# Self-attention with one head per 64 rows of the array, row maxima over 1024 scores at once, and the turned output in the bank of the sums

### What does this kernel compute?

```python
def _L0_attn_ref(x, q_w1, ..., proj_w, proj_b):
    HEADS = 16
    Bx, Nx, C = x.shape                      # 2, 1024, 256
    hd = C // HEADS                          # 16
    scale = hd ** (-0.5)
    def split_heads(t):
        return t.reshape(Bx, Nx, HEADS, hd).transpose(0, 2, 1, 3)
    q = split_heads(_mlp(x, q_w1, q_b1, q_w2, q_b2))
    k = split_heads(_mlp(x, k_w1, k_b1, k_w2, k_b2))
    v = split_heads(_mlp(x, v_w1, v_b1, v_w2, v_b2))
    attn = jnp.einsum('bhqd,bhkd->bhqk', q, k) * scale
    attn = jax.nn.softmax(attn, axis=-1)
    out = jnp.einsum('bhqk,bhkd->bhqd', attn, v)
    out = out.transpose(0, 2, 1, 3).reshape(Bx, Nx, C)
    return out @ proj_w + proj_b
```

### What does the change do?

- Each head of a pair has half of the array's rows: the first at partitions 0 to 63, the second at 64 to 127. For that, q holds high, low, high and k high, high, low, so 48 rows per head (the product of the two low parts is left out), and one row of maxima instead of two. `score_rows` and `score_cols` alternate between the halves.
- VectorE takes the maximum of 1024 scores (two banks) in one instruction, negated, straight into `nm`; there are two such double banks in place of three single ones. The combining reduction over `mx` and the low part of the maxima are gone.
- The maxima are turned into a place of the ring `s1`, two rows of chunks ahead (LEAD 2) instead of three.
- The output is turned into the bank `pv` of the sums themselves, so the first `values` of the next pair waits for `normalise` (`to_done`). `values` runs at the half steps in `weigh_at`, and `prob` has six buffers instead of four.
- A pair is loaded by 12 DMAs of 16 partitions instead of 8 of 32 and one of zeros.

```diff
@@ -349,72 +349,86 @@
 def self_attention_heads(nc, glob, scr):
 
 
+
+
     NQ = N // P
     NPR = B * NH // 2
     SB = 3
-    LEAD = 3
-    PB = 4
-    KR = 4 * HD + 2
-    NLD = 16 * 9
+    LEAD = 2
+    PB = 6
+    KS = 3 * HD
+    KR = KS + 1
+    NLD = 16 * 12
+    NU = 2 * NQ
     with ExitStack() as stack:
         c = Ctx(nc, stack)
-        qs = c.sb("at_qs", [KR, SB, 2, N], F32R)
-        ks = c.sb("at_ks", [KR, SB, 2, N], F32R)
-        zero = c.sb("at_zero", [2, 2, N], F32R)
+        qs = c.sb("at_qs", [P, SB, N], F32R)
+        ks = c.sb("at_ks", [P, SB, N], F32R)
+        ones = c.sb("at_ones", [1, N], F32R)
         prob = c.sb("at_prob", [P, PB, 4, 512])
         outT = c.sb("at_outT", [P, 2, 512])
-        mx = c.sb("at_mx", [P, SB, 2 * NQ, 2])
-        nm = c.sb("at_nm", [P, 2 * NQ])
-        nmp = c.sb("at_nmp", [2 * NQ, 2, P], F32R)
+        nm = c.sb("at_nm", [P, 2, NU])
+        nmp = c.sb("at_nmp", [NU, 2, P], F32R)
         rc = c.sb("at_rc", [P, 4, 4, 1])
-        s1 = c.ps("at_s1", [P, 3, 512])
+        s1 = c.ps("at_s1", [P, 2, 1024])
         s2 = c.ps("at_s2", [P, 3, 512])
         pv = c.ps("at_pv", [P, 512])
-        turned = c.ps("at_turned", [P, 512])
         ld = c.sems(*[f"b_ld{i}" for i in range(SB)])
         mrow = c.sems(*[f"b_mrow{i}" for i in range(SB)])
-        (s1_ready, s1_done, s2_ready, p_ready, pv_ready, out_ready, to_ready, to_done, nm_ready, tm_ready,
-         nmp_ready, const_ready) = c.sems(
+        s1_ready, s1_done, s2_ready, p_ready, pv_ready, out_ready, to_ready, to_done, const_ready, one_rows = c.sems(
             "b_s1_ready", "b_s1_done", "b_s2_ready", "b_p_ready", "b_pv_ready", "b_out_ready", "b_to_ready",
-            "b_to_done", "b_nm_ready", "b_tm_ready", "b_nmp_ready", "b_const_ready")
+            "b_to_done", "b_const_ready", "b_one_rows")
         V, ATT, ident = glob["V"], glob["ATT"], glob["ident"]
-        to = turned[:].rearrange("p (c j d) -> p j c d", c=4, j=4)
-        tm = turned[0:2 * NQ, 0:P]
+        to = pv[:].rearrange("p (c j d) -> p j c d", c=4, j=4)
+
+        def first(a):
+            return (NU + 1) * a - 1 if a else 0
+
+        def place(a, u):
+
+
+            return first(a) + u + (1 if a and u >= 2 else 0)
+
+        def turned_at(a):
+            return first(a + 1) + (2 if a + 1 < NPR else 0)
 
         def ahead(i, kt):
-
-            a, ch = i + 1 + (kt + LEAD) // NQ, (kt + LEAD) % NQ
-            return (a, ch) if a < NPR else None
+            return i + 1 + (kt + LEAD) // NQ, (kt + LEAD) % NQ
+
+        def order(kt):
+
+            return [(kt, 1, 0), (kt, 1, 1), (kt, 0, 0), (kt, 0, 1)]
 
         with nc.Block() as block:
             @block.sync
             def _(sp):
                 c.clear_others(sp)
+
                 def load(i):
                     q = i % SB
-                    rows = slice(2 * i * HD, 2 * (i + 1) * HD)
-                    for part in range(2):
-                        for k in (part, part + 2):
-                            sp.dma_start(qs[k * HD:(k + 1) * HD, q].bitcast(F32),
-                                         scr["qk"][0, part, rows, :].rearrange("(h r) n -> r h n", h=2))\
-                              .then_inc(ld[q], 16)
-                        for k in (2 * part, 2 * part + 1):
-                            sp.dma_start(ks[k * HD:(k + 1) * HD, q].bitcast(F32),
-                                         scr["qk"][1, part, rows, :].rearrange("(h r) n -> r h n", h=2))\
-                              .then_inc(ld[q], 16)
-                    if i == 0:
-                        sp.wait_ge(const_ready, 1)
-                    sp.dma_start(qs[4 * HD:KR, q].bitcast(F32), zero[:].bitcast(F32)).then_inc(ld[q], 16)
+                    for h in range(2):
+                        at, r0 = 64 * h, (2 * i + h) * HD
+                        part = [[scr["qk"][br, l, r0:r0 + HD, :] for l in range(2)] for br in range(2)]
+                        for k, l in enumerate((0, 1, 0)):
+                            sp.dma_start(qs[at + k * HD:at + (k + 1) * HD, q].bitcast(F32), part[0][l])                              .then_inc(ld[q], 16)
+                        for k, l in enumerate((0, 0, 1)):
+                            sp.dma_start(ks[at + k * HD:at + (k + 1) * HD, q].bitcast(F32), part[1][l])                              .then_inc(ld[q], 16)
 
                 def maxima(i):
                     q = i % SB
-                    sp.wait_ge(nmp_ready, i + 1)
-                    for part in range(2):
-                        sp.dma_start(qs[4 * HD + part:4 * HD + part + 1, q].bitcast(F32)
-                                     .rearrange("a h (q r) -> a (h q) r", r=P), nmp[:, part, :].bitcast(F32))\
+                    sp.wait_ge(s1_done, turned_at(i) + 1)
+                    for h in range(2):
+                        sp.dma_start(qs[64 * h + KS:64 * h + KR, q].bitcast(F32)
+                                     .rearrange("a (q r) -> a q r", r=P), nmp[h * NQ:(h + 1) * NQ, i % 2].bitcast(F32))\
                           .then_inc(mrow[q], 16)
 
-                for i in range(SB):
+                load(0)
+                sp.wait_ge(const_ready, 1)
+                for q in range(SB):
+                    for h in range(2):
+                        sp.dma_start(ks[64 * h + KS:64 * h + KR, q].bitcast(F32), ones[:].bitcast(F32))\
+                          .then_inc(one_rows, 16)
+                for i in range(1, SB):
                     load(i)
                 maxima(0)
                 for i in range(NPR - 1):
@@ -425,72 +439,80 @@
 
             @block.tensor
             def _(pe):
-                pe.wait_ge(const_ready, 1)
-
-                def score_rows(i, u):
-                    q, n = i % SB, 32 * i + u
-                    h, qt, kh = u // 16, u // 2 % NQ, u % 2
-                    if u == 0:
-                        pe.wait_ge(ld[q], NLD * (i // SB + 1))
-                    if n >= 3:
-                        pe.wait_ge(s1_done, n - 2)
-                    pe.matmul(s1[:, n % 3], qs[:, q, h, qt * P:qt * P + P], ks[:, q, h, kh * 512:kh * 512 + 512],
-                              start=True, stop=True).then_inc(s1_ready, 1)
-
-                def score_cols(i, kt, j):
-                    q, n = i % SB, 32 * i + 4 * kt + j
-                    if kt == 0 and j == 0:
+                def score_rows(a, u, kh):
+                    q, n = a % SB, place(a, u)
+                    qt, at = u // 2, 64 * (u % 2)
+                    if u == 0 and kh == 0:
+                        pe.wait_ge(ld[q], NLD * (a // SB + 1))
+                    if kh == 0 and n >= 2:
+                        pe.wait_ge(s1_done, n - 1)
+                    mm = pe.matmul(s1[:, n % 2, kh * 512:kh * 512 + 512], qs[at:at + KS, q, qt * P:qt * P + P],
+                                   ks[at:at + KS, q, kh * 512:kh * 512 + 512], start=True, stop=True)
+                    if kh:
+                        mm.then_inc(s1_ready, 1)
+
+                def turn_maxima(a):
+                    n = turned_at(a)
+                    pe.wait_ge(s1_done, place(a, NU - 1) + 1)
+                    pe.wait_ge(s1_done, n - 1)
+                    pe.transpose(s1[0:NU, n % 2, 0:P], nm[:, a % 2], ident[:]).then_inc(s1_ready, 1)
+
+                def score_cols(i, m, kt, h, qh):
+                    q, n = i % SB, 32 * i + 4 * kt + m
+                    at = 64 * h
+                    if kt == 0 and m == 0:
                         pe.wait_ge(mrow[q], 32 * (i // SB + 1))
                     if n >= 3:
                         pe.wait_ge(p_ready, n - 2)
-                    pe.matmul(s2[:, n % 3], ks[:, q, j // 2, kt * P:kt * P + P],
-                              qs[:, q, j // 2, j % 2 * 512:j % 2 * 512 + 512],
-                              start=True, stop=True).then_inc(s2_ready, 1)
-
-                def turn_maxima(i):
-                    pe.wait_ge(nm_ready, i + 1)
-                    if i > 1:
-                        pe.wait_ge(to_done, i - 1)
-                    pe.transpose(tm, nm[:], ident[:]).then_inc(tm_ready, 1)
+                    pe.matmul(s2[:, n % 3], ks[at:at + KR, q, kt * P:kt * P + P],
+                              qs[at:at + KR, q, qh * 512:qh * 512 + 512], start=True, stop=True).then_inc(s2_ready, 1)
 
                 def turn_out(i):
                     pe.wait_ge(out_ready, i + 1)
-                    pe.wait_ge(nmp_ready, min(i + 2, NPR))
-                    if i:
-                        pe.wait_ge(to_done, i)
                     for k in range(4):
-                        t = pe.transpose(turned[:, k * P:k * P + P], outT[:, i % 2, k * P:k * P + P], ident[:])
+                        t = pe.transpose(pv[:, k * P:k * P + P], outT[:, i % 2, k * P:k * P + P], ident[:])
                     t.then_inc(to_ready, 1)
 
                 def values(i, kt):
                     pe.wait_ge(p_ready, 32 * i + 4 * kt + 4)
                     if kt == 0 and i:
-                        pe.wait_ge(out_ready, i)
```

(127 more changed lines are left out.)

### What did one profiled run look like?

How to read it: one execution, slowest core, us unless ns; L and a number is a source line. 1 busy time by engine, 2 the same in 40 slices (tenths; PEclk the granted TensorE clock), 3 DMA queues, 4 the chain that set the end, 5 groups by cost and what they waited for, 6 DMA issues and landing times. The chain is left out here.

```text
span 2220.4 us, 25544 instructions
## 1 busy us (share of the span) xinstructions
PE 1966.5 (89%) x8988; PEld 1385.5 (62%) x8988; DVE 1299.6 (59%) x2215; ACT 771.3 (35%) x1379; POOL 288.8 (13%) x280
## 2 busy tenths in 40 slices
PE   7999979999999737998899994999948886999997
PEld 5888944555554434667777772455536664888786
DVE  5445275888886334664533374677755895354453
ACT  4544314666667312223111111544411331222221
POOL 4101000000000100003610041453420000000000
PEclk9999955999999878997999996999978997999999
DMA  6213141334331031003822122000002450000000
GB/s 197 81 56 96 39 58 20 40 48 51 40 40 21 7 97 45 0 0 103 281 82 63 55 70 90 1 1 1 0 8 78 154 166 23 1 10 0 9 10 10
DMA packets 74773, 119.43 MB, mean 54 GB/s; under 512 B 9675, under 2 KB 55435, under 8 KB 74635
## 3 DMA queue, kind: packets, MB, share of 16 engines
q1 hardware_dynamic: 55979, 81.92, 15.3%
q0 software_dynamic: 13072, 31.00, 4.5%
q10 hardware_dynamic: 5616, 5.11, 0.7%
HBM read 90.06 MB, written 27.43 MB: 53 GB/s over the span
## 5 line engine op out<-in xcount | busy, mean ns | idle before, releaser
L530 DVE TENSOR_REDUCE at_mx<-at_s 128x1 f32<-128x512 f32 x512 | 320.6, 682 | 74.0 <-PE at_s L437 73.9
L515 ACT ACTIVATE at_prob<-at_s 128x512 f32<-128x512 f32 x512 | 268.1, 604 | 168.3 <-PE at_s L446 168.1
L2105 PE MATMUL i_hb<-i_h,mlp_w 128*128 128x512 f32 x1280 | 302.9, 399 | 2.3 <-DVE i_h L2215 2.3
L2105 PEld LDWEIGHTS i_hb<-i_h,mlp_w 128*128 128x128 f32 x1280 | 240.4, 190 | 63.8 <-DVE i_full L2237 5.7
L437 PE MATMUL at_s<-at_ks,at_qs 66*128 66x512 f32 x512 | 220.9, 447 | 12.6 <-DMA at_qs<-at_zero 12.6
L446 PE MATMUL at_s<-at_qs,at_ks 66*128 66x512 f32 x512 | 222.6, 442 | 3.1 <-ACT at_prob L515 3.1
L1763 PE MATMUL g_ch<-g_ws,g_hT 128*128 128x512 f32 (+1 forms) x448 | 185.7, 555 | 4.4 <-DVE g_qk L1882 3.2
L446 PEld LDWEIGHTS at_s<-at_qs,at_ks 66*128 66x128 f32 x512 | 101.5, 200 | 112.4 <-ACT at_prob L515 71.2
L183 PE MATMUL qkv_hb<-qkv_xs,qkv_w 128*128 128x512 f32 x576 | 136.0, 396 | 15.2 <-DVE qkv_w L256 13.0
L470 PE MATMUL at_pv<-at_prob,V 128*17 128x512 f32 x1024 | 142.1, 630 | 0.0
L437 PEld LDWEIGHTS at_s<-at_ks,at_qs 66*128 66x128 f32 x512 | 107.1, 210 | 45.1 <-issue 12.8
(11 more groups left out here) (299 smaller groups left out, 2965.0 us busy)
## 6 DMA issues: line engine op xcount, KB each, us to landing
h_share<-in_mlp_shares_dram SPq DMA_DIRECT2D x16, 704.0 KB, 4.0
scr_qk<-qkv_parts SPq DMA_DIRECT2D x16, 512.0 KB, 2.8
at_qs<-scr_qk SPq DMA_DIRECT2D x64, 128.0 KB
at_ks<-scr_qk SPq DMA_DIRECT2D x64, 128.0 KB
f_egu<-in_w_gu_dram SPq DMA_DIRECT2D x8, 704.0 KB
qkv_w<-in_w_dram POOLq DMA_DIRECT2D x5, 1024.0 KB, 6.2
X<-in_w_dram SPq DMA_DIRECT2D x5, 1024.0 KB, 6.1
scr_slots_x<-f_zeros SPq DMA_DIRECT2D x39, 128.0 KB, 1.9
```

The costliest lines, as they stand in the source:

```text
L515: act.activation(prob[:, kt % PB, j], s2[:, n % 3], ACT.Exp, scale=float(HD) ** -0.5)\
L530: dve.reduce_max(mx[:, i % SB, u // 2, u % 2:u % 2 + 1], s1[:, n % 3], AX.X).then_inc(s1_done, 1)
L2105: mm = pe.matmul(out, read(lhsT(part)), read(rhs(part)), start=k == 0 and part == 0, stop=k == last and part == 1)
```

### How fast was the old version?

| | us |
|---|---|
| median of 3 executions | 2221.48 (2209.52 to 2222.58) |
| the profiled execution | 2222.01 |
| its span | 2220.4 |
| PE busy | 1966.5 (89%) |
| DVE busy | 1299.6 (59%) |
| ACT busy | 771.3 (35%) |

### What happened to the run time?

New time over old: 0.9937, so faster.

The changed kernel took 2198.88 us (median of 9 executions, 2197.34 to 2207.37), the kernel before 2213.79 us (9 executions, 2207.28 to 2224.82). The ratio is 0.9937 with a 95% interval of 0.9912 to 0.9963: 0.4 to 0.9% faster, where 3.4% was forecast. The profiled execution took 2207.37 us, with a span of 2205.8 us. Both profiled executions (2222.01 and 2207.37 us) lie at the slow end of their kernel's times: of the changed kernel's nine executions six took 2197 to 2199 us, and those of the kernel before lie near 2210 or near 2223 us.

What follows compares the result with a forecast made beforehand. With row halves overlapping, VectorE instead of TensorE was to bound the heads: 21.5 us per pair against 26 saves about 67 us over 15 pairs, prologue and tail some 8; 2221 - 75 gives 2146 us, range 2115 to 2190.

Steps and rivals of the forecast that it cites:

- 8 at the start and the end of the stretch: Prologue with fewer, longer reductions and the last pair's tail, at ScalarE's 2.1 us per chunk: some 8 us saved.
- 26 us before: First self-attention heads, kernel before: a pair of heads takes 26 us, with TensorE setting the pace.
- 21.5 us after, at a full clock: First self-attention heads, changed kernel: 21.5 us per pair, VectorE setting the pace; saves about 67 us over 15 pairs.
- VectorE's part: Per pair: reductions of 1024 at 1.15 us each, 18.5 us, and 19.5 us with copy, reciprocal and product.
- the term for its waits: VectorE, per pair: 0.5 to 1 us for little slack in two double banks, about 1 us for later maxima.
- A full clock throughout: Unstated assumption: TensorE's 2.1 us per chunk and 17 to 18 us per pair carry no clock term.
- products on different halves of the array's rows overlap: Score products on TensorE: row halves overlap as columns do; a chunk takes 2.1 us instead of 3.02 us.
- the 0.95 us forecast for eight: TensorE, per chunk: eight score products take about 0.95 us when row halves overlap.
- that case near 2220 us: Halves don't overlap: TensorE's chunk stays at 3.0 us, time near 2220 us; chance of within 1% was 0.08.
- the strongest way to slower: No overlap, plus maxima DMA exposed by 2 us in each of 16 pairs: 2253 us; slower by over 1%, 0.05.
- The exposed DMA of the maxima: Maxima leave one chunk later: two issues of 0.58 us and 1.9 us to landing unhidden, about 1 us per pair.
- The tail: Last pair, where ScalarE's 2.1 us per chunk rules: with the prologue, saves some 8 us.

### Why was the prediction wrong?

It forecast 2146 us (2115 to 2190) and a gain of 75 us, 67 of them in 15 pairs of heads and 8 at the start and the end of the stretch; the kernel took 2198.9 us and gained 15. The size was wrong by a factor of five, and the right direction was luck: of the profiled execution's 14.6 us, the start of the heads gave 31.5 us that no step had forecast, and everything else together lost 16.8 us.

**Main cause.** The changed kernel makes TensorE's work per pair shorter but uneven, and the granted clock falls to 1.2 GHz in most pairs. (A half step is four score products, a sixteenth of a pair; the V products are those of the exponentials with V.) Turning the output in the bank of the sums keeps the V products out of five half steps at the start of each pair, and all ten falls between 350 and 680 us begin in such a stretch. In the pair looked at closely the clock went from 1.00 to 0.50 at about 573.6 us and came back at about 583.9 us, and eight V instructions took 1.91 us in place of 1.05 us. Over 350 to 680 us the clock was 0.89 and a pair took 24.66 us, as long as in the kernel before (24.64 us). Issuing the score products of just those half steps twice held the clock at 1.00 and brought the pair down to 23.67 us, with more work; the same doubling in half steps that have V products brought the clock only to 0.94, and the pair took 25.33 us. With the output turned in another bank and the V products spread out, the clock was 0.99, the pair took 23.06 us and the kernel 2181.4 us, 1.4% less than the kernel before. So the bank shared by sums and turned output is what opens the stretch, and the stretch is what costs the clock. The page "TensorE: Matmul & The Clock Gate" of the Trainium skill says, in "Part 1: The HAM clock gate", that low clock is the default state and that activity releases it; the fall in the sparse stretch agrees in direction, but TensorE counted as busy for 95% of 350 to 680 us, and its clock fell all the same.

**The step that failed.** The forecast took 26 us for a pair before and 21.5 us after, 4.5 us times 15 pairs. The runs showed 24.64 and 24.66 us, no difference at all. Three terms were off, of which the clock is the largest:

- *26 us before.* This is not a steady pair. It fits the whole stretch of 16 pairs (from the first column product, 325.2 us, to the last reciprocal, 742.4 us, 26.1 us each), whose start ran at 1.2 GHz (clock 0.50 until about 384 us); eight of the chunks of 3.02 us that the forecast itself had read make 24.2 us. From the reciprocal of one pair's normalisation to that of the next, in the steady part, a pair took 24.64 us. This costs the forecast 1.4 us per pair.
- *21.5 us after, at a full clock.* A pair that ran nearly all at a full clock took 22.8 us (528.55 to 551.35), and with the output turned elsewhere most pairs took 22.9 us. VectorE's part was sized well: it was busy for 19.6 us of the 22.8 (19.5 were forecast), and reductions of 1024 in a row take 1.17 us each (2.35 us for two; 1.15 were forecast). Too small was the term for its waits, 3.2 us where about 2 were forecast: 0.2 to 0.4 us before most reductions, 0.49 us of TensorE for ScalarE in a half step without V products, and 0.78 us of VectorE after it has copied the maxima. This costs 1.3 us per pair.
- *A full clock throughout.* It was not questioned, although the profile before showed that both levels occur in this stretch. Measured was 0.89. This costs the remaining 1.9 us (24.66 less 22.8). Over 15 pairs the three terms make about 20, 20 and 28 us, which is all of the 67 us forecast there.

**What was right.** The forecast expected that products on different halves of the array's rows overlap. They do: row and column products on different halves start at the same moment, 559.67 us. Put in the same half they stood 0.24 us apart, four of them up to the V products took 1.15 us instead of 0.67 us, and the kernel 2357 us. (0.67 us is still more than half of the 0.95 us forecast for eight: the second two start 0.34 us after the first two, and V 0.33 us after them.) The Trainium skill, "TensorEngine Tiling (Array Packing)", section "Key Properties", states that different tiles can load weights and multiply in parallel; the trace agrees. So the overlap is worth much more than the net 15 us, through the time of the products and through the clock that goes with it: without it the changed kernel is 6.4% slower than the one before. The forecast had priced that case near 2220 us and 2253 us as the strongest way to slower; both were far too low.

**The exposed DMA of the maxima** was forecast at 1 us per pair. TensorE's weight loads waited 5.0 us for it in all, 0.3 us per pair: the forecast was too high, and this is of no weight.

**The tail** was forecast to save time and lost 13.0 us: the last two reciprocals came 48.7 us after the third last, against 35.7 us. About 3.6 us of that are no loss, since in the changed kernel the reciprocal stands earlier in its pair; from the start of the 15th pair to the last reciprocal the changed kernel lost 9.4 us. The clock fell at 696 us, again in a stretch without V products, and did not come back before the last reciprocal at 724.2 us; the last pair has no row products either. A row product beside each column product of the last pair brought it to 40.4 us, so 8.3 us of the 9.4 us came back with the clock. The last 1 us is open; the clock was still 0.61 to 0.71 between 680 and 690 us in that run.

**The start** gave 31.5 us in the two profiled executions (28.5 us up to the start of the third pair), and nothing of that size was forecast. The first column product came 4.6 us earlier (320.67 against 325.23 us), and the first two pairs took 24.4 and 25.0 us instead of 40.0 and 33.3 us. Much of this goes with the clock: the kernel before ran at 0.50 until about 384 us, the changed one until about 335 us. With all score products of a half step in one half of the array, the clock stayed at 0.50 until after 420 us, while in all five profiled kernels with overlapping halves it rose before 340 us, so overlap is linked with the early rise. But not all of it is clock or overlap: that same kernel with neighbours in one half, at 0.50 throughout its first pair, took 35.9 us for it, 4.1 us less than the kernel before. How the rest divides between the overlap itself and the clock was not separated. What the chip counts as activity was not tested, nor whether the start of the kernel before varies among its executions, whose times spread over 18 us; only one execution of each was profiled here.

### What carries over to other kernels?

When a matmul stretch is made shorter by overlap, look at the clock of windows of 2 to 4 us, and not only at the mean: here some 7 us without V products cost the full clock for about 7 us, at times 10 us, in ten of 13 pairs. Judge sharing a PSUM bank not only by the wait it adds but by the hole it opens in TensorE's work; here giving the turned output another place, with no bank more, and spreading the V products brought 2198.9 us down to 2181.4 us. Take the time of a repeated unit from mark to mark in the steady part, not from the stage divided by its units, as start and end may run at another clock; and between two kernels, check that the mark stands at the same place of the unit.

### What was not expected of the hardware?

- Added matmuls made the kernel faster: 300 more, issued only in sparse half steps, took it from 2198.9 to 2188.9 us, at a clock of 1.00 instead of 0.89.
- A busy TensorE is no sign of a full clock. Busy for 317 of 330 us, the kernel with its neighbours in one half ran at 0.66; busy for 330 of 330 us, with 66 rows of one head per product, the kernel before ran at 0.95, and at 1.00 from 385 us on. Why 48 rows without overlap hold the clock so much worse is not settled.
